# A two-layer decoder on one core: feed-forward by bit masks, mask and maxima in two steps, squares halved before their sum, and a new order of steps

## What was changed

In f, the clamp goes, the fraction is masked out of the rounded value's bits instead of being computed from index and value, the left GELU waits for the index alone, and the last step has one input. In x1, the mask add becomes a step of its own, with its own area per `tt`, and the second scores wait for it instead of for the maxima. In a0, x0 and l, VectorE adds the two halves of the squares and TensorE sums them with one matmul; in m, GpSimd adds them. The router's scratch moves to another area, the x0 key product waits for the weights, and every entry of `DUE` is new.

```diff
 DUE = {
-    "f": (43.561, {"fx": 1495.221, "ix0": 1511.431, "b0": 1516.03, ...
-    "x1": (26.35, {"vc": 2230.786, "fk": 2236.043, "qc": 2238.338, ...
-    "m": (55.162, {"experts": 2435.464, ... "n2": 2596.453, "rs2": 2598.527, "ro": 2615.743}),
+    "f": (51.782, {"up0": 2009.108, "ix0": 2016.158, "fr0": 2016.262, ...
+    "x1": (61.313, {"kz": 2790.646, ... "m0": 2848.334, "o0": 2870.004, "m1": 2874.135, ...
+    "m": (50.391, {"hs": 3351.082, ... "rs2": 3513.204, ... "n2": 3543.338, "ro": 3588.158}),
...
 def ln_sums(s):
+                    if s in HALVED:
+                        pe.wait_ge(sem("ln_halved"), nth(HALVED[s], b))
+                        pe.matmul(bank(j, 1 if s in ATT else 3)[:, 0:S], const("ones"), rden[j][:, 0:S], start=True,
+                                  stop=True).then_inc(sem("ln_sums"), 1)
+                        return
...
 def prep_keys(s, j):
                     if s == "x0":
+                        pe.wait_ge(sem("weights_loaded"), WEIGHTS_LOADED)
...
 def cross_scores(s, tt):
-                    else:
-                        pe.wait_ge(sem("att_max0"), nth(ATT[s], b))
+                    elif s == "x0":
+                        pe.wait_ge(sem("att_max0"), nth(ATT[s], b))
+                    else:
+                        pe.wait_ge(sem("x1_own0"), b + 1)
...
 def m_sums(b):
-                sums(bank(j, 3)[:, 0:S], const("ones"), m_squares[j]).then_inc(sem("m_sums"), 1)
+                pe.matmul(bank(j, 3)[:, 0:S], const("ones"), m_squares[j][:, 0, :], start=True, stop=True)\
+                    .then_inc(sem("m_sums"), 1)
...
 def f_gelu_left(hf):
-                    act.wait_ge(sem("f_fraction"), twice(b, hf))
+                    act.wait_ge(sem("f_index"), twice(b, hf))
...
+            def halve(s):
+                def step(b):
+                    j = b % 2
+                    dve.wait_ge(sem("ln_squared"), nth(NORM[s], b))
+                    dve.tensor_tensor(rden[j][:, 0:S], rden[j][:, 0:S], rden[j][:, S:2 * S], ALU.add)\
+                        .then_inc(sem("ln_halved"), 1)
...
+            def x1_own(tt):
+                def step(b):
+                    j = b % 2
+                    dve.wait_ge(sem(f"att_scores{tt}"), nth(ATT["x1"], b))
+                    dve.wait_ge(sem("x1_fk4"), b + 1)
...
+                    own = masked[tt][j].rearrange("p (a b c) -> p a b c", a=4, b=4)
+                    dve.tensor_tensor(own, scores, mask, ALU.add).then_inc(sem(f"x1_own{tt}"), 1)
...
 def f_index(hf):
-                    link(dve.tensor_scalar(value, hidden, MAGIC, MAGIC + 1024, ALU.add, ALU.min))
-                    dve.tensor_scalar(index, value, MAGIC + 32, MAGIC64, ALU.subtract, ALU.add)\
+                    link(dve.tensor_scalar(value, hidden, MAGIC, 0.0, ALU.add, ALU.add))
+                    dve.tensor_scalar(index.bitcast(I32), value.bitcast(I32), -64, None, ALU.bitwise_and)\
                         .then_inc(sem("f_index"), 1)
 def f_fraction(hf):
-                    dve.scalar_tensor_tensor(out=value, in0=index, scalar=63 * MAGIC, in1=value, op0=ALU.subtract,
-                                             op1=ALU.subtract).then_inc(sem("f_fraction"), 1)
+                    bits = value.bitcast(I32)
+                    dve.tensor_scalar(bits, bits, 63, None, ALU.bitwise_and).then_inc(sem("f_fraction"), 1)
 def f_value(hf):
-                    link(dve.tensor_tensor(right, left, right, ALU.subtract))
-                    link(dve.tensor_tensor(right, right, fraction, ALU.mult))
+                    link(dve.tensor_tensor(right, right, left, ALU.subtract))
+                    link(dve.tensor_tensor(right, right, fraction.bitcast(I32), ALU.mult))
-            def f_over(hf):
-                    link(dve.tensor_scalar(fraction, hidden, MAGIC, MAGIC + 1024, ALU.add, ALU.max))
 def f_hidden(hf):
-                    dve.scalar_tensor_tensor(out=hidden, in0=value, scalar=2 * MAGIC + 1024, in1=over,
-                                             op0=ALU.subtract, op1=ALU.add).then_inc(sem("f_hidden"), 1)
+                    dve.tensor_scalar(hidden, value, MAGIC, 0.0, ALU.subtract, ALU.add).then_inc(sem("f_hidden"), 1)
...
+            spare = [flat_w[:, used + D * i:used + D * i + D] for i in two]
 def m_router(b):
-                            out=part(j, 2560 + D * (e % 2), D), in0=h2[j][:, tt, :], in1=wt["m_router"][:, e, :],
+                            out=spare[e % 2], in0=h2[j][:, tt, :], in1=wt["m_router"][:, e, :],
...
+            def m_halve(b):
+                j = b % 2
+                pool.wait_ge(sem("m_squared"), b + 1)
+                pool.tensor_tensor(m_squares[j][:, 0, :], m_squares[j][:, 0, :], m_squares[j][:, 1, :], ALU.add)\
+                    .then_inc(sem("m_halved"), 1)
```

More of the change, by code:

```diff
@@ L42 @@
 MAGIC = 1.5 * 2.0 ** 23
-MAGIC64 = 64 * MAGIC
 NEG = -3.3895313892515355e38
@@ L50 @@
 DUE = {
[3 rows of a table removed]
-    "prep": (0, {"weights": 653.335, "masks": 653.345, "ctxT": 820.772, "ctx": 830.601, "k0": 864.451,
-        "kc0": 940.844, "maps": 948.325, "mapc": 1071.598, "bo": 1078.345, "bof": 1094.916, "kc1": 1133.118,
-        "k1": 1178.916, "conv": 1315.944, "turned": 1693.299, "pads": 1693.309}),
[28 rows of a table removed]
[4 rows of a table added]
+    "prep": (0, {"weights": 724.806, "masks": 724.816, "ctx": 834.923, "ctxT": 839.065, "k0": 870.664,
+        "kc0": 947.18, "maps": 982.845, "mapc": 1037.178, "bo": 1093.416, "kc1": 1165.239, "k1": 1178.064,
+        "bof": 1213.402, "conv": 1528.954, "turned": 1727.2, "pads": 1727.21}),
[26 rows of a table added]
+        "sum": 3514.919, "mom": 3518.97, "res": 3526.708, "n2": 3543.338, "ro": 3588.158}),
 }
@@ L89 @@
 ATT = {"x0": 0, "x1": 1, "m": 2}
+HALVED = {"a0": 0, "x0": 1, "l": 2}
 Q = {"a0": 0, "x0": 1, "x1": 2, "m": 3}
@@ L170, in shape_constants @@
     put("nth", r + 1)
-    put("left", -MAGIC64 / 256)
-    put("right", -MAGIC64 / 256 + 0.25)
+    put("left", -MAGIC / 256)
+    put("right", -MAGIC / 256 + 0.25)
     put("magic", MAGIC)
@@ L318, in part_one @@
         fk4T = [part(j, 4404, S) for j in two]
-        masked = [part(j, 4660, H * C) for j in two]
+        masked = [[part(j, 4660 + H * C * tt, H * C) for j in two] for tt in range(TT)]
         fH, fB, fC, fE = ([part(j, 2048 * i, 2048) for j in two] for i in range(4))
@@ L775, in m_sums @@
                 j = b % 2
-                pe.wait_ge(sem("m_squared"), b + 1)
+                pe.wait_ge(sem("m_halved"), b + 1)
                 if b >= 2:
@@ L1278, in a0_p @@
                 last.then_inc(sem("a0_p"), 1)
+            def halve(s):
[4 more added lines that the diff above has]
+                        .then_inc(sem("ln_halved"), 1)
+                return step
             def add(s, bias):
@@ L1315, in step @@
                     j = b % 2
[L1316 to L1325, removed]
+                    if s == "x0":
+                        dve.wait_ge(sem(f"att_scores{tt}"), nth(ATT[s], b))
+                        scores = ps[j][:, :].rearrange("p (a k) -> p a k", a=4)[:, :, 0:4 * C]\
+                            .rearrange("p a (b c) -> p a b c", c=C)
+                    else:
+                        dve.wait_ge(sem(f"x1_own{tt}"), b + 1)
+                        scores = masked[tt][j].rearrange("p (a b c) -> p a b c", a=4, b=4)
+                    dve.tensor_reduce(mx[j][:, tt, :].rearrange("p (a b) -> p a b", a=4), scores, AX, ALU.max)\
                         .then_inc(sem(f"att_max{tt}"), 1)
@@ L1329, in step @@
                         minus_max(s, j, b)
+                return step
+            def x1_own(tt):
[3 more added lines that the diff above has]
+                    dve.wait_ge(sem("x1_fk4"), b + 1)
+                    scores = ps[j][:, :].rearrange("p (a k) -> p a k", a=4)[:, :, 0:4 * C]\
+                        .rearrange("p a (b c) -> p a b c", c=C)
+                    mask = fk4[j][:, tt, :].unsqueeze(1).unsqueeze(1).broadcast_to([P, 4, 4, C])
+                    own = masked[tt][j].rearrange("p (a b c) -> p a b c", a=4, b=4)
+                    dve.tensor_tensor(own, scores, mask, ALU.add).then_inc(sem(f"x1_own{tt}"), 1)
                 return step
@@ L1398, in step @@
                 def step(b):
-                    _, value, index, _ = halves(b % 2, hf)
+                    _, value, _, _ = halves(b % 2, hf)
                     dve.wait_ge(sem("f_index"), twice(b, hf))
-                    dve.scalar_tensor_tensor(out=value, in0=index, scalar=63 * MAGIC, in1=value, op0=ALU.subtract,
-                                             op1=ALU.subtract).then_inc(sem("f_fraction"), 1)
+                    bits = value.bitcast(I32)
+                    dve.tensor_scalar(bits, bits, 63, None, ALU.bitwise_and).then_inc(sem("f_fraction"), 1)
                 return step
@@ L1414, in f_value @@
                 return step
-            def f_over(hf):
-                def step(b):
-                    hidden, fraction, _, _ = halves(b % 2, hf)
```

(20 more changed lines are left out.)

## The computation

```python
def _layernorm(x, axis=-1, eps=1e-05):
    m = jnp.mean(x, axis=axis, keepdims=True)
    v = jnp.var(x, axis=axis, keepdims=True)
    return (x - m) / jnp.sqrt(v + eps)

def pwlin_gelu_basic(x, mantissa_bits_in, mantissa_bits_out):   # 33 breakpoints on [-4, 4]
    xq = float2fix(x, mantissa_bits_in)
    y = jnp.interp(xq, _PWL_X, _PWL_Y)
    y = jnp.where(xq > 4.0, xq, jnp.where(xq < -4.0, jnp.float32(0.0), y))
    return float2fix(y, mantissa_bits_out)

x = _layernorm(x + _L0_attn_ref(...))    # stage a0
x = _layernorm(x + _L0_xattn_ref(...))   # x0: cross attention, 16 heads, 77 keys
x = _layernorm(x + _L0_ffn_ref(...))     # f: 256 -> 1024 -> 256 with the function above
x = _layernorm(x + _L1_attn_ref(...))    # l: chunked linear attention
x = _layernorm(x + _L1_xattn_ref(...))   # x1: cross attention, scores - m_in * 1e6 before softmax
x = _layernorm(x + _L1_ffn_ref(...))     # m: conv, causal attention, then top-1 of 4 experts
```

## The kernel as it stood

| | before |
|---|---|
| median of 3 runs (lowest, highest) | 1229.72 us (1225.49, 1232.68) |
| the profiled execution, its span | 1225.41 us, 1223.6 us |
| mean granted clock of TensorE | 0.948 |
| TensorE busy (matmul) | 1051.7 us, 86% |
| VectorE busy | 656.8 us, 54% |
| ScalarE busy | 467.8 us, 38% |
| GpSimd busy | 114.0 us, 9% |

### Profiler output for the unedited kernel

How to read it: one execution, slowest core, us unless ns; L and a number is a source line. 1 busy time by engine, 2 the same in 40 slices (tenths; PEclk the granted TensorE clock), 3 DMA queues, 4 the chain that set the end, 5 groups by cost and what they waited for, 6 DMA issues and landing times. The chain is left out here.

```text
span 1223.6 us, 20582 instructions
## 1 busy us (share of the span) xinstructions
PE 1051.7 (86%) x8450; PEld 727.5 (59%) x8451; DVE 656.8 (54%) x1095; ACT 467.8 (38%) x741; POOL 114.0 (9%) x210
## 2 busy tenths in 40 slices
PE   7998999878888899977878879999997379999995
PEld 6886566666666676654545545655554246566663
DVE  2354244379999533357666566788884612222321
ACT  2332455576777444434334324344332011111110
POOL 0000000000000000000000000000000014334342
PEclk9999999989999899989899699999997689999998
DMA  9400000000000000000000050000001501011110
GB/s 284 122 1 1 1 2 2 1 1 1 1 1 1 1 1 2 1 11 4 7 4 1 1 206 10 18 19 26 20 19 52 190 18 32 28 35 34 34 34 16
DMA packets 29515, 38.02 MB, mean 31 GB/s; under 512 B 8528, under 2 KB 25916, under 8 KB 28413
## 3 DMA queue, kind: packets, MB, share of 16 engines
q1 hardware_dynamic: 26557, 28.75, 7.2%
q0 software_dynamic: 2736, 7.08, 2.0%
q10 hardware_dynamic: 144, 1.05, 0.2%
HBM read 30.58 MB, written 6.68 MB: 30 GB/s over the span
## 5 line engine op out<-in xcount | busy, mean ns | idle before, releaser
L1835 PE MATMUL ps<-w_up,hT 128*128 x304 | 135.9, 600 | 0.6 <-ACT hT L1869 0.6
L1835 PEld LDWEIGHTS ps<-w_up,hT 128*128 128x128 f32 x304 | 57.1, 193 | 66.0 <-issue 65.9
L1971 DVE TENSOR_TENSOR hid<-ps,silu 128x1024 f32<-128x1024 f32 x19 | 23.3, 1225 | 117.4 <-ACT silu L1878 117.4
L1844 PE MATMUL ps<-w_down,hidT 128*128 x304 | 70.4, 386 | 2.8 <-DVE hidT L1965 2.8
L940 ACT ACTIVATE rden<-R 128x512 f32<-128x512 f32 x40 | 25.1, 627 | 123.4 <-DVE R L1292 102.1
L1844 PEld LDWEIGHTS ps<-w_down,hidT 128*128 128x128 f32 x304 | 58.8, 194 | 19.0 <-issue 11.7
L1878 ACT ACTIVATE silu<-ps 128x1024 f32<-128x1024 f32 x19 | 19.5, 1024 | 122.5 <-PE ps L1835 122.5
L687 PE MATMUL ps<-XT,w_up 128*128 128x256 f32 x256 | 60.6, 392 | 4.0 <-ACT rstd L953 4.0
L393 PE MATMUL ps<-XT,w_up 128*128 128x256 f32 x256 | 60.1, 383 | 1.1 <-ACT rstd L953 1.1
L1345 DVE TENSOR_REDUCE mx<-ps 128x8 f32<-128x2048 f32 (+1 forms) x24 | 54.9, 2289 | 10.9 <-PE ps L831 10.7
L393 PE MATMUL ps<-oT,w_up 128*128 128x256 f32 x192 | 54.1, 431 | 6.5 <-DVE oT L1374 4.5
(11 more groups left out here) (343 smaller groups left out, 2179.9 us busy)
## 6 DMA issues: line engine op xcount, KB each, us to landing
w_up<-in_e_up SPq DMA_DIRECT2D x7, 1024.0 KB, 8.9
w_down<-in_e_down SPq DMA_DIRECT2D x4, 1024.0 KB, 10.3
XT<-in_x SPq DMA_DIRECT2D x8, 256.0 KB, 5.2
w_up<-in_f_w SPq DMA_DIRECT2D x2, 1024.0 KB, 7.8
residual_rows<-w_down SPq DMA_DIRECT2D x4, 256.0 KB, 2.1
h_rows<-w_down SPq DMA_DIRECT2D x4, 256.0 KB, 2.1
residual_rows<-big SPq DMA_DIRECT2D x4, 256.0 KB, 2.1
h_rows<-big SPq DMA_DIRECT2D x4, 256.0 KB, 2.1
```

Of the source, the lines that this page charges most:

```text
L1835: mm = pe.matmul(ps[0][:, 512 * c:512 * c + 512], hT[:, kt, :], w_up[:, kt, bass.ds(e * (2 * FFE) + 512 * c, 512)], start=kt == 0, stop=kt ...
L1844: mm = pe.matmul(ps[1][:, 1536:1536 + D], hidT[:, P * m:P * m + P], w_down[:, m, bass.ds(e * D, D)], start=m == 0, stop=m == FFE // P - 1)
L1971: dve.tensor_tensor(hid[:, :], ps[0][:, FFE:2 * FFE], silu[:, :], ALU.mult).then_inc(sem("expert_hidden"), 1)
```

## Measured

Change in run time: +1.8%.

| | before | after |
|---|---|---|
| median (lowest to highest) | 1231.2 us (1225.49 to 1233.04) | 1252.36 us (1251.27 to 1253.39) |
| ratio to before, 95% interval | | 1.018 (1.0143 to 1.0216) |
| the profiled execution, its span | 1225.41, 1223.6 us | 1253.39, 1251.5 us |
| TensorE busy, VectorE busy | 1051.7, 656.8 us | 1053.3, 646.1 us |
| mean granted clock | 0.948 | 0.929 |

The kernel is slower, by 21 us in the medians and 27.9 us between the two profiled executions (that of before, 1225.41 us, lies at the low end of its times). VectorE has less to do. TensorE's busy time is as long as before, although 24 layer norms have one matmul fewer, and its mean clock is lower (0.929 in place of 0.948).

The account below looks back on a forecast made before the run. No engine was taken to bind the whole kernel, so it summed by stage: 19 (feed-forward) + 8 + 2 (sums) + 10 (second cross attention) - 3 (order) = 36 us saved, giving 1194 us, range 1168 to 1216.

Parts of the forecast that it names:

- the new order of steps may cost or give some at the stage borders, and I count 3 us lost: At the borders between stages, reordered steps could cost or gain time; counted as 3 us lost.
- Feed-forward, batches 17.2 us apart and 19 us saved: Feed-forward: VectorE's work falls from 18.7 to 15.2 us per batch, TensorE needs 16.4; 2.4 us saved on each of eight.
- Sums with one matmul, counted at 8 us: 24 layer norms each lose one 256-column matmul, 0.44 us of TensorE, 10.6 us in all; 8 us counted.
- For the last attention 2 us were counted: Last attention, where GpSimd adds the halves of the squares: 2 us saved.
- Second cross attention, 10 us because the mask alone frees the bank 1.44 us earlier: Second cross attention: TensorE waits on maxima; earlier bank release saves 1.2 us on each of eight, about 10 us.
- The way to slower that was named: Integer masks at 1.22 us or worse, 5 us gaps per batch in 24 attention batches; near 1250 us; slower given 0.05.

## Review

### Why the prediction was wrong

It forecast 1194 us, faster; the kernel took 1252.36 us against 1231.2. The main cause of the measured slowdown is the new order of the steps on the engines, not the new operations: with all new operations in the old order the kernel took 1219.07 us (ratio 0.990), and with the new order kept but for the last stage and the first batch of two stages, 1203.21 us (0.979). So of the 58 us between forecast and time, about half is the order, counted at 3 us lost where it cost 33, and about half the operations, counted at 39 us where they gained 12.6 in the old order.

**The step that failed: "the new order of steps may cost or give some at the stage borders, and I count 3 us lost".** Against the kernel before, the changed one lost 51 us in four places; against the new operations in the old order it lost 54 us there and got 25 back elsewhere, 13.7 of them in the second cross attention and 8.0 in linear attention.

- Last batch to routing, 13.6 us. The router of batch 6 was put behind the last batch's sum. A 4 MB load waits for it, and started at 977.25 us in place of 943.70, ahead of the last two stores in the same queue; those stores were issued at 983.31 and 986.21 and the second part began only at 994.0. With only the router's step put right behind its norm, the stretch was 10.2 us again, as before, and the kernel took 1230.88 us. Of the loss I estimate some 3 us for VectorE's own order, in which that router ran ahead of the last batch's norm: the data of the last store was ready 7.5 us after the last sum in place of 4.6.
- The last stage, 12.1 us: 214.5 us from the first batch's sum to the last in place of 202.4. With that stage's old order put back it took 198.8 us, new operations and all, and the kernel 1221.4 us. TensorE's busy time in the stage was 187.3 us at a clock of 0.92 in the changed kernel and 178.0 us at 0.97 with the old order of the stage, for the same 2182 records, and its wait for the maxima 8.2 us in place of 1.4. Which of the moves costs this is open: the router's place alone gave 3 us of it.
- The borders into the feed-forward and into the last stage, 12.2 and 13.1 us. Before, the next stage's first batch ran beside the last batch of the stage ahead; in the new order it stood behind it on each engine. With only the first batch's first steps moved back, these stretches were 23.4 us (37.4 without that) and 53.2 us (64.6), and the kernel took 1233.13 us.

The new order stood in the diff: the table is the order, and each engine takes its steps strictly in it. The prediction priced the operations line by line, and the table, which rewrites every line of the order, by a guess. Sorting the entries at each border and at the end, and asking what a step that moved is waited for by, could have shown both borders and the tail, some 39 us; the wait of the load for the router is in the store queue's code.

**Feed-forward, batches 17.2 us apart and 19 us saved: mis-sized.** The integer masks ran at 0.69 us as assumed, and VectorE was no longer full (15.61 of 20 us). But the batches came 18.7 us apart in place of 19.6, the last one 21.5 in place of 20.0, and the stage's eight sums took 133.5 us in place of 137.4: 3.9 us saved. In the old order they took 133.2, so the new order isn't what held it back. TensorE's waits between 310 and 390, before and then after (total, times, longest):

```profile
PE ps L399 <- DVE R L1440: 6.8, 4, 1.7
PE ps L399 <- ACT rden L940: 3.1, 4, 0.8
PE ps L701 <- DVE w_down L1427: 1.5, 2, 0.8
PE ps L701 <- DVE big L1427: 1.5, 2, 0.8
```

```profile
PE ps L399 <- DVE R L1464: 8.9, 5, 1.8
PE ps L399 <- ACT rden L949: 3.3, 4, 0.8
```

TensorE is busy 17.40 of 20 us, so it works 17.40 / 20 x 18.7 = 16.3 us per batch, and waits 1.8 us for VectorE's last sum and 0.8 us for the squares of the layer norm: 18.9. Those two waits were there before and stayed when the interpolation got faster; only the third, 0.8 us per batch for the hidden values (the last two of the rows of before), went. The prediction took TensorE's busy time plus a little for the new pace, where it should have added the waits that stay.

**Sums with one matmul, counted at 8 us: 4.5 us.** In the old order, where only the operations differ, linear attention went from 14.8 to 14.3 us per batch, the 0.44 us that was priced, but the first two stages by only 0.1 and 0.2, and first to last add the three gained 1.1, 1.3 and 2.1 us. In the first cross attention TensorE now waits 0.2 us per batch for VectorE's add (1.4 us in six waits), about half of what the matmul gave; there it was busy 97.7 of 106.5 us before, less than the 18.98 of 20 that was read in linear attention and taken for all three. In the first attention the cause is open. In the new order linear attention's batches are 13.6 us apart. For the last attention 2 us were counted and, with its old order put back, 3.6 gained.

**Second cross attention, 10 us because the mask alone frees the bank 1.44 us earlier: right size by luck, wrong reason.** From first to last add the stage went from 137.0 to 128.0 us. But with the second scores waiting for the maxima again it had the same 17.6 us between batches, and the kernel took 1249.77 us. So the new order of the stage gave it. In that order both value products of the batch ahead stand between the first and the second scores; TensorE's clock over the stage was 0.92 in place of 0.88, and its busy time 100.7 us in place of 110.9. With the early release and the old order the stage took 141.7 us, longer than before: TensorE no longer waited 7.0 us in six for the second scores, but 13.9 in place of 10.6 for the last maxima, at a clock of 0.82 over the stage. Whether the new order needs the mask add as a step of its own isn't shown.

**The way to slower that was named** ended at 1250 us, close to what came, but by slow masks and gaps of 5 us in each of 24 attention batches. The masks ran at 0.69 us. Longer batches at a lower clock came mainly in the last stage, by 1.7 us per batch in the mean (12.1 us in all; 1.9 us in the first attention); linear attention and the second cross attention got faster. That the number is close is luck.

### What to carry to other kernels

Where a kernel orders its steps by a table, the table is the schedule: read a change of it at the borders between stages and at the end, before pricing any operation. A step that nothing on its own engine needs can still be what a large transfer waits for; delayed, that transfer gets in front of the stores that the end waits for. And where a stage's fullest engine is relieved, add to the next engine's work the waits in it that the change leaves alone, which the waits view of before shows: in the one stage here where it was tried, that gave 18.9 us for a measured 18.7.

### What the runs showed of the hardware

- A mask of 128 x 1024 integers, one input and the output in SBUF, took 0.69 us, as the float operation of the same shape did. The Trainium skill's page "VectorE: DVE Perf Modes", section "What auto-detection actually checks", gives a single source and a destination in SBUF, with outermost dimensions that are even or equal, as what the mode 2×_2P takes. The trace agrees, for integers as for floats: with two inputs in SBUF the operations of this size took 1.22 us.
- The router's reductions, two SBUF inputs each, take 0.42 us, but in four of the eight batches the first two took 0.95 and 1.48 us when they met GpSimd's adds, and GpSimd's add of 128 x 256 took 1.22 us in place of 0.73 where VectorE's add with two SBUF inputs (L1534) ran ahead of it (timeline of the changed kernel; the second fence is GpSimd's add with the last stage's old order, where VectorE runs a reduction from PSUM at that time):

```profile
858.63 0.69 DVE L1534 TENSOR_TENSOR qT<-big 128x512 f32<-128x512 f32 x1
858.70 1.22 POOL L1662 TENSOR_TENSOR w_down<-w_down 128x256 f32<-128x256 f32 x1 [30.38 <-ACT w_down L1144]
...
859.24 0.95 DVE L1589 CUSTOM_DVE_ANT_0 w_up<-w_down,w_up 128x256 f32<-128x256 f32 x1
...
859.88 1.45 POOL L1668 TENSOR_TENSOR big<-big,R 128x512 f32<-128x512 f32 x1
...
860.12 1.48 DVE L1589 CUSTOM_DVE_ANT_0 w_up<-w_down,w_up 128x256 f32<-128x256 f32 x1
...
861.65 0.42 DVE L1589 CUSTOM_DVE_ANT_0 w_up<-w_down,w_up 128x256 f32<-128x256 f32 x1
```

```profile
855.09 0.72 POOL L1662 TENSOR_TENSOR w_down<-w_down 128x256 f32<-128x256 f32 x1 [11.78 <-ACT w_down L1144]
```

The Trainium skill's page "SBUF — State Buffer", section "SBUF: two separate sides", says that a VectorE operation with two SBUF inputs and a GpSimd operation that reads SBUF take a shared pair of ports in turn, each for its whole length. The trace agrees: GpSimd's add at 858.70 ends 0.60 us after VectorE's two-input L1534 (859.32), and VectorE's second reduction ends 0.27 us after GpSimd's add of 859.88 (861.33), with 1.6 us lost by VectorE here.
- A store issued behind 4 MB of loads in the same queue took 2.85 us to issue in place of 0.37, and the second part began 7.8 us after the last store's issue in place of 3.7.
